# Feed-forward of an audio tower: the mixture for two examples in one piece, the biases by products with ones, gate and convolution pieces in other steps

**Profiler page.** One profiled execution on the slowest core, in us unless ns is written; L12 is line 12 of the kernel. 1 busy time (PEld: TensorE's weight loads), 2 busy tenths in 40 slices (PEclk: granted clock), 3 DMA queues, 4 the chain that ended last, 5 costly groups with the idle time before them and its releaser, 6 DMA issues.

```text
span 639.6 us, 18784 instructions
## 1 busy us (share of the span) xinstructions
PE 605.2 (95%) x5389; PEld 486.4 (76%) x5389; DVE 537.0 (84%) x1746; ACT 514.3 (80%) x1645; POOL 319.9 (50%) x553
## 2 busy tenths in 40 slices
PE   5998678999999999999999899999999999999997
PEld 2564335788888888888877688888888888988875
DVE  1689879999999999999987788888888888888663
ACT  2899737999999999999997577887777877887764
POOL 2336765987777777777785233333333233333120
PEclk9999857999999999999999999999999999999999
DMA  4420000000000000000000000000000000000001
GB/s 120 122 73 14 4 2 0 3 3 0 0 0 0 0 0 0 0 0 0 0 3 2 2 8 23 23 24 24 23 19 24 24 24 19 24 24 24 28 24 37
DMA packets 19903, 11.84 MB, mean 19 GB/s; under 512 B 10302, under 2 KB 19576, under 8 KB 19868
## 3 DMA queue, kind: packets, MB, share of 16 engines
q1 hardware_dynamic: 19310, 11.27, 6.5%
q10 hardware_dynamic: 558, 0.14, 0.1%
HBM read 5.15 MB, written 6.14 MB: 18 GB/s over the span
## 4 chain that ended last, share of the span: by engine, by line
PE 73%; DVE 8%; issue 2%; ACT 2%; DVEq 0%; POOL 0%; ACTq 0%; POOLq 0%
PE bank L1341 8%; PE bank L846 7%; PE bank L1293 7%; PE bank L958 6%; PE bank L1354 6%; PE bank L945 6%; PE bank L1317 5%; PE bank L1304 3%; PE bank L854 3%; PE bank L1327 3%; PE bank L1276 2%; PE bank L1315 2%; PE bank L884 2%; PE bank L861 2%; PE bank L1306 2%
## 5 line engine op out<-in xcount | busy, mean ns | idle before, releaser
L1162 POOL TENSOR_TENSOR kl<-kf,kh 125x768 f16<-125x768 f32 x64 | 105.1, 1642 | 9.4 <-POOL kh L1156 1.1
L1561 POOL TENSOR_TENSOR f_rstd<-f_vare,neg_half 125x1 f32<-125x1 f32 x64 | 35.9, 561 | 126.5 <-DVE f_vare L1480 126.3
L974 ACT ACTIVATE kf<-bank,ln 125x384 f32<-125x384 f32 x128 | 74.3, 582 | 10.5 <-PE bank L854 5.5
L979 ACT ACTIVATE qf<-bank,ln 128x375 f32<-128x375 f32 x128 | 73.5, 574 | 1.7 <-PE bank L861 0.3
L1156 POOL CAST kh<-kf 125x768 f16<-125x768 f32 x64 | 52.6, 822 | 41.2 <-ACT kf L974 41.0
L1405 ACT ACTIVATE f_prob<-bank,f_nmax 125x125 f32<-125x125 f32 x192 | 66.8, 357 | 1.8 <-DVE f_nmax L1476 1.3
L1032 DVE TENSOR_REDUCE mxk<-bank 125x6 f32<-125x384 f32 x128 | 65.3, 551 | 2.2 <-PE bank L846 0.8
L1032 DVE TENSOR_REDUCE mx_all<-bank 125x384 f32 (+1 forms) x128 | 67.0, 529 | 0.1
L1069 DVE TENSOR_REDUCE cbd<-bank 64x90 f32<-64x270 f32 x128 | 55.3, 432 | 0.9
L958 PE MATMUL bank<-w_vo,rnT 84*125 84x192 f32 x256 | 52.6, 328 | 1.8 <-ACT rnT L1020 1.8
L1354 PE MATMUL bank<-f_wp,f_mixT 128*125 128x192 f32 (+1 forms) x256 | 52.9, 328 | 0.5 <-ACT f_mixT L1395 0.5
(11 more groups left out here) (228 smaller groups left out, 2103.6 us busy)
## 6 DMA issues: line engine op xcount, KB each, us to landing
out<-h_all SPq DMA_DIRECT2D x64, 93.8 KB
xg<-in_x SPq DMA_DIRECT2D x16, 195.3 KB
f_w<-in_f_w SPq DMA_DIRECT2D x1, 304.0 KB
f_w<-in_f_w SPq DMA_DIRECT2D x2, 152.0 KB
wqk_a<-in_wq SPq DMA_DIRECT2D x1, 144.0 KB
wqk_a<-in_wk SPq DMA_DIRECT2D x1, 144.0 KB
wv_a<-in_wv SPq DMA_DIRECT2D x1, 144.0 KB
projb<-in_projb SPq DMA_DIRECT2D x1, 144.0 KB
```

What stands on the lines that cost most here:

```text
L974: nc.scalar.activation(kf[u % 2][:, half * HALF:(half + 1) * HALF], B_X[half][0:S, 0:HALF], ACT.Exp, bias=ln4[0:S, :]).then_inc(a["ek"], 1)
L979: nc.scalar.activation(qf[u % 4][:, 3 * half:3 * half + 3, 0:S], B_X[half][:, 0:3 * S].rearrange("p (n s) -> p n s", n=3), ACT.Exp, bias=l ...
L1162: nc.gpsimd.tensor_tensor(kl[(j - KQ) % 2][0:S, :], kf[(j - KQ) % 2][:, :], kh[(j - KQ) % 2][0:S, :], ALU.subtract).then_inc(g["kl"], 1)
```

**Old kernel.**

| | before |
|---|---|
| time, median of 3 runs | 641.83 us (640.97 to 642.0) |
| profiled execution, its own time | 641.4 us |
| profiled execution, span | 639.6 us |
| TensorE products / weight loads busy | 605.2 us (95%) / 486.4 us (76%) |
| VectorE / ScalarE / GpSimd busy | 537.0 us (84%) / 514.3 us (80%) / 319.9 us (50%) |
| mean granted clock of TensorE | 0.973 |

**Reference program.**

```python
gate = softmax(relu(x @ Wg1 + bg1) @ Wg2 + bg2)         # three experts
w_e = weights of the best two of the three, softmaxed again
q, k = split(x @ Wqk + bqk)                             # 3 experts x 64 each
for e in range(3):
    ve = x @ Wv[e] + bv[e]
    if e == 0:
        qe = conv3(qe) + conv_b                         # along the frames
    elif e == 1:
        ke, ve = concat(ke, glob), concat(ve, glob)     # masked away: 4 columns behind the 125
    ys[e] = softmax(mask(qe @ ke.T / 8)) @ ve           # causal
h = h + concat(ys[e] * w_e[e]) @ Wp + bp
```

**Patch.**

- The mixture runs once in two steps for two examples. Experts 0 and 1 of each example go to the upper and lower half of 125 columns of the bank as before; expert 2 of the even example goes to the upper half and expert 2 of the odd example to the lower half of a third 125 columns. One evacuation of 128 x 375 replaces two smaller ones per example. The output projection picks the wanted half by weights that are zero in the other half, for which `f_wp` gets a third block.
- The values get their bias as a 126th row (loaded once into the value tiles); the 126th row of the transposed probabilities is the softmax's sum times the weight, since the sum is now kept as a 126th column of the probabilities. The product with ones for the values' bias shrinks to the 32 columns of the gate's hidden layer and comes last in its group.
- The output's bias is a bf16 product of ones with the split bias ahead of the output projection, and `f_bparts` holds the output's bias in place of the values'.
- The output projection comes a step later (lag 15), the drain has 16 steps, the loop's body holds 16 steps.
- The three convolution pieces, the sum and reciprocal of the gate's softmax, GpSimd's `keep` and its `rstd` stand at other places in the step or in other steps.

```diff
--- before.py
+++ after.py
@@ -75,7 +75,7 @@
         f_wl = sb("f_wl", [128, 2, FW], f32r)
         f_bqk = sb("f_bqk", [128, 3])
         f_bparts = sb("f_bparts", [128, DIM + NH], bf16)
-        f_wp = sb("f_wp", [128, 2, DIM])
+        f_wp = sb("f_wp", [128, 3, DIM])
         f_wg2 = sb("f_wg2", [S, NE, NH + 1])
         less_b = sb("less_b", [3, 2])
         f_cw = sb("f_cw", [HD, 3])
@@ -108,7 +108,7 @@
         pdr = tmp("pdr", [KP, HX], f32r)
         headsb = tmp("headsb", [KB, HEADS * M], bf16)
         f_w = tmp("f_w", [128, 2, FW])
-        f_bvg = tmp("f_bvg", [3, DIM + NH])
+        f_bpg = tmp("f_bpg", [3, DIM + NH])
         y_all = tmp("y_all", [S, BATCH, NY])
         xg = [tmp(f"xg{i}", [S, G, FRAME]) for i in range(4)]
         heads = tmp("heads", [KB, HEADS * M])
@@ -149,9 +149,10 @@
             (bd[:, :], ins["bd"]), (causal[:, :], ins["causal"]),
             (f_w[:, 0, :], ins["f_w"][0:128, :]), (f_w[0:64, 1, :], ins["f_w"][128:DIM, :]),
             (f_w[64:128, 1, :], ins["f_w"][128:DIM, :]), (f_bqk[:, :], ins["f_bqk"]),
-            (f_bvg[:, :], ins["f_bvg"].broadcast_to([3, DIM + NH])),
+            (f_bpg[:, DIM:DIM + NH], ins["f_bvg"][:, DIM:DIM + NH].broadcast_to([3, NH])),
+            (f_bpg[:, 0:DIM], ins["f_bp"].broadcast_to([3, DIM])),
             (f_wp[:, 0, :], ins["f_wp"][0:128, :]), (f_wp[0:HD, 1, :], ins["f_wp"][128:DIM, :]),
-            (f_wp[HD:HD + 1, 1, :], ins["f_bp"]),
+            (f_wp[HD:128, 2, :], ins["f_wp"][128:DIM, :]),
             (f_wg2[:, :, :].rearrange("p e n -> p (e n)"), ins["f_wg2"].broadcast_to([S, NE * (NH + 1)])),
             (less_b[:, :], ins["less_b"]), (f_cw[:, :], ins["f_cw"]), (f_cb[:, :], ins["f_cb"]),
         ]
...
@@ -320,16 +321,16 @@
             att(i * 4 + j, j, i)
     for t in range(start // 4 * 4, start):
         att(t, t % 4, t // 4)
-    ramp = -(-FFN_SKEW // 8)
+    ramp = -(-FFN_SKEW // 16)
     if before is not None:
         before(start)
-    for t in range(8 * ramp):
+    for t in range(16 * ramp):
         both(start + t, t)
-    with eng.Fori(ramp, BATCH // 8) as i:
-        for j in range(8):
-            mix(i * 8 + j, j, i)
+    with eng.Fori(ramp, BATCH // 16) as i:
+        for j in range(16):
+            mix(i * 16 + j, j, i)
     for t in range(BATCH, BATCH + FFN_SKEW):
-        mix(t, t % 8, t // 8)
+        mix(t, t % 16, t // 16)
 
 
 def there(t, items):
...
@@ -1203,14 +1203,14 @@
 
 
     gprod = sb("f_gprod", [S, G, NE, NH + 1])
-    vv = [sb(f"f_v{i}", [S, DIM]) for i in range(8)]
+    veven, vodd = sb("f_veven", [SP, 8, DIM]), sb("f_vodd", [SP, 4, DIM])
     k01 = [sb(f"f_k01{i}", [128, G, S]) for i in range(2)]
     qk2 = [sb(f"f_qk2{i}", [128, G, S]) for i in range(2)]
-    prob = [sb(f"f_prob{i}", [S, NE, S]) for i in range(2)]
-    probT = [sb(f"f_probT{i}", [S, NE, S]) for i in range(2)]
...
+    ZS, ZT, VS, TL, TA, LG, SC, PT, MX, OT, OA = 1, 2, 6, 6, 8, 10, 12, 13, 14, 15, FFN_SKEW
+    N_SET = 14
+
+
+    CONV = ((0, TA), (1, TA + 1), (None, 0), (2, TA + 3))
     PASSES = [(0, f_wh, 0), (0, f_wl, 0), (2, f_wh, 0), (1, f_wh, 1), (1, f_wl, 1)]
 
     def zpart(n, u, s=slice(None)):
         return zTl[u][:, s] if n == 2 else zTh[u][:, n, s]
 
+    def value(k):
+        return vodd[:, k % 8 // 2, :] if k % 2 else veven[:, k % 16 // 2, :]
+
     def col(x):
         return x.rearrange("p (b n) -> p b n", n=1)
 
     def sync(sp):
+        for dst, n in ((veven, 8), (vodd, 4)):
+            src = bv[:, 0:DIM].rearrange("a (b n) -> a b n", b=1).broadcast_to([1, n, DIM])
+            sp.dma_start(dst[S:SP, :, :], src).then_inc(bv_in, 16)
+
         def step(t, j, i):
             b = t - OA
             if there(b, BATCH):
...
@@ -1295,15 +1305,20 @@
                 last.then_inc(p["score"], 1)
         def step1(t, j, i):
             b = t - MX
-            if there(b, BATCH):
-                if opening(b):
+            if (j - MX) % 2 and there(b, BATCH):
+                if isinstance(b, int) and b == 1:
                     pe.wait_ge(att_a["rnT"], BATCH)
+                    pe.wait_ge(bv_in, 32)
+                if due(b - 1):
+                    pe.wait_ge(a["mixT"], pairs(i, j, MX))
+                even, odd = value(j - MX - 1), value(j - MX)
                 pe.wait_ge(a["probT"], b + 1)
                 pe.wait_ge(a["v"], b + 1)
-                x, y = vv[(j - MX) % 8], probT[(j - MX) % 2]
-                nc.tensor.matmul(B_MIX[0:HD, 0:S], x[:, 0:HD], y[:, 0, :], start=True, stop=True)
-                nc.tensor.matmul(B_MIX[HD:128, 0:S], x[:, HD:128], y[:, 1, :], start=True, stop=True)
-                nc.tensor.matmul(B_MIX[0:HD, S:2 * S], x[:, 128:DIM], y[:, 2, :], start=True, stop=True)\
+                for n, x, y in ((0, even, probT[0]), (1, odd, probT[1])):
+                    nc.tensor.matmul(B_MIX[0:HD, n * S:(n + 1) * S], x[:, 0:HD], y[:, 0, :], start=True, stop=True)
+                    nc.tensor.matmul(B_MIX[HD:128, n * S:(n + 1) * S], x[:, HD:128], y[:, 1, :], start=True, stop=True)
+                nc.tensor.matmul(B_MIX[0:HD, 2 * S:3 * S], even[:, 128:DIM], probT[0][:, 2, :], start=True, stop=True)
+                nc.tensor.matmul(B_MIX[HD:128, 2 * S:3 * S], odd[:, 128:DIM], probT[1][:, 2, :], start=True, stop=True)\
                     .then_inc(p["mix"], 1)
             b = t - VS
             if there(b, BATCH):
@@ -1312,19 +1327,21 @@
                     pe.wait_ge(att_d["max"], 4 * BATCH)
                 if due(b):
                     pe.wait_ge(a["hid"], b)
-                nc.tensor.matmul(B_V[0:S, 0:DIM + NH], onesb[:, 0:S], f_bparts[:, :], start=True, stop=False)
                 for k, (x, w, r) in enumerate(PASSES):
-                    last = nc.tensor.matmul(B_V[0:S, 0:DIM + NH], zpart(x, u, s)[:, 0:S], w[:, r, 2 * DIM:FW],
-                                            start=False, stop=(k == len(PASSES) - 1))
-                last.then_inc(p["v"], 1)
+                    nc.tensor.matmul(B_V[0:S, 0:DIM + NH], zpart(x, u, s)[:, 0:S], w[:, r, 2 * DIM:FW],
+                                     start=(k == 0), stop=(k == len(PASSES) - 1), skip_group_check=True)
+                nc.tensor.matmul(B_V[0:S, DIM:DIM + NH], onesb[:, 0:S], f_bparts[:, DIM:DIM + NH], start=False, stop=True,
+                                 skip_group_check=True).then_inc(p["v"], 1)
         def step2(t, j, i):
             b = t - PT
             if there(b, BATCH):
                 if opening(b):
                     pe.wait_ge(att_d["rn"], BATCH)
+                if (j - PT) % 2:
+                    pe.wait_ge(a["probT"], b)
                 pe.wait_ge(d["prob"], b + 1)
                 for e in range(NE):
-                    last = nc.tensor.transpose(B_PT[0:S, e * S:(e + 1) * S], prob[(j - PT) % 2][:, e, :], ident[0:S, 0:S])
+                    last = nc.tensor.transpose(B_PT[0:SP, e * S:(e + 1) * S], prob[(j - PT) % 2][:, e, :], ident[0:S, 0:S])
                 last.then_inc(p["probT"], 1)
             b = t - TL
             s = (j - TL) % 4
@@ -1347,13 +1364,15 @@
             if there(b, BATCH):
                 if opening(b):
                     pe.wait_ge(att_d["h"], BATCH)
-                pe.wait_ge(a["mixT"], b + 1)
+                odd = (j - OT) % 2
+                if not odd:
+                    pe.wait_ge(a["mixT"], pairs(i, j, OT) + 1)
                 if due(b):
                     pe.wait_ge(d["out"], b)
-                for n, k in enumerate((128, HD + 1)):
-                    last = nc.tensor.matmul(B_OUT[0:S, 0:DIM], mixT[(j - OT) % 2][0:k, n, :], f_wp[0:k, n, :],
-                                            start=(n == 0), stop=(n == 1))
-                last.then_inc(p["out"], 1)
+                x = mixT[(j - OT) % 4 // 2]
+                nc.tensor.matmul(B_OUT[0:S, 0:DIM], onesb[:, 0:S], f_bparts[:, 0:DIM], start=True, stop=False)
+                nc.tensor.matmul(B_OUT[0:S, 0:DIM], x[:, odd, :], f_wp[:, 0, :], start=False, stop=False)
+                nc.tensor.matmul(B_OUT[0:S, 0:DIM], x[:, 2, :], f_wp[:, 1 + odd, :], start=False, stop=True).then_inc(p["out"], 1)
         return step, step1, step2
 
     def scalar(act):
@@ -1386,13 +1405,10 @@
                     nc.scalar.activation(k2[u][0:HD, :, :], src[HD:128], ACT.Identity, bias=f_bqk[HD:128, 2:3])\
                         .then_inc(a["tile"], 1)
             b = t - MX
-            if there(b, BATCH):
-                if opening(b):
-                    act.wait_ge(g["one"], 2)
-                act.wait_ge(p["mix"], b + 1)
-                x = mixT[(j - MX) % 2]
-                nc.scalar.activation(x[:, 0, :], B_MIX[:, 0:S], ACT.Copy)
-                nc.scalar.activation(x[0:HD, 1, :], B_MIX[0:HD, S:2 * S], ACT.Copy).then_inc(a["mixT"], 1)
+            if (j - MX) % 2 and there(b, BATCH):
+                act.wait_ge(p["mix"], pairs(i, j, MX) + 1)
+                nc.scalar.activation(mixT[(j - MX) % 4 // 2][:, :, :], B_MIX[:, 0:3 * S].rearrange("p (n s) -> p n s", n=3),
```

(109 more changed lines are left out.)

6 lines of the change are left out of this document (3 added, 3 removed).

**After the run.** Change in run time: -1.4%.

| | before | after |
|---|---|---|
| time, median | 641.89 us (640.97 to 642.0) | 632.19 us (631.95 to 633.71) |
| span of the profiled execution | 639.6 us | 630.0 us |
| TensorE products busy | 605.2 us (95%) | 592.2 us (94%) |
| VectorE / ScalarE / GpSimd busy | 537.0 / 514.3 / 319.9 us | 536.7 / 503.8 / 323.5 us |

The ratio after to before is 0.9857, with a 95% interval of 0.9839 to 0.9875: 9.7 us less. The forecast was 633.5 us with a range of 630 to 638.

A forecast was written before the change was run, and what follows sets the result against it. The prediction took TensorE's order of products to bound the feed-forward's steady stage. It summed 641.8 - 8.5 (mixture) - 1 (bias) + 1 = 633.5 us, range 630 to 638.

The forecast's parts named there:

- TensorE's order of products as the limit: Feed-forward's steady stage: TensorE busy 50 of 50 us, so time saved on VectorE (41.36) or ScalarE (40.22) is worth nothing.
- The way to be slower that the forecast named: Steady stage: pair's products do not overlap and output projection waits for evacuation; 0.1 us per step lost, near 647 us.
- The mixture's term: Mixture on TensorE: two examples take 0.77 us instead of 1.12, 0.17 us less per step, -8.5 us over about 50 steps.
- The bias term: Value and output projections: 224-column product (0.24 us) replaced by 32- and 192-column ones at 0.1 us each; counted -1 us.
- The moved convolution and gate pieces: Convolution and gate pieces: they move on engines that have slack, so no time was counted for them.
- The end: Kernel's end: one more short step, +1 to +2 us, and shorter tail steps from ScalarE's smaller evacuation, about -1 us.
- a step more: Kernel's end: output projection one step later adds a short step with a 0.65 us projection and an addition, +1 to +2 us.
- a shorter evacuation: Kernel's tail: ScalarE's smaller evacuation shortens the steps a little, for about -1 us.

**Why the forecast came out right, and which of its terms did not.**

**The main cause.** The kernel became 9.7 us faster (641.89 to 632.19 us) because the mixture runs once for two examples. With the mixture run in every step again and all else as changed, the kernel took 646.04 us, 13.9 us more than with pairs. In the steady stage this is 0.269 us per step, or 0.54 us for two examples.

**TensorE's order of products as the limit: right.** TensorE was busy for 50 of 50 us before and after at the full granted clock. One more 125-column product per pair made a step 0.100 us longer, and leaving out the 192-column bias product made it 0.110 us shorter. ScalarE's 10.5 us of saved work (514.3 to 503.8 us) did not set the pace: the run with the mixture in every step kept the single evacuation per pair and lost the whole gain. The way to be slower that the forecast named, an output projection that waits for that evacuation, did not show: from 500 to 520 us the chain of waits holds TensorE's products alone.

**The mixture's term, forecast at 0.17 us per step: right in its mechanism, too small in its size.** It counted 0.35 us per pair: the slot (the time of one 125-column product in TensorE's order) that the two third products share, 0.21, and the first product's 0.25 us once less, which is 0.14 more than a later product adds. Both are there: an extra product in one half cost 0.20 us per pair, and the chain has 0.25 us for each entry. Not counted here was the way out. Behind half-wide products the five passes of the value projection add 0.74 us, behind the full-wide scores 0.54. The change takes this way once in two steps, which saves another 0.20 us per pair and makes up the measured 0.54. The way in and the way out, 0.34 us per pair, are worth more than the slot. The scores are float32 products like the mixture, so a change of operand type to the value projection is in both figures. That the 0.34 us comes from the change of width is argued from where it stands in the chain; no run changes the width alone.

The Trainium skill, "TensorEngine Tiling (Array Packing)", Key Properties, says that changing the tiling mode drains TensorE, and that different tiles can load weights and multiply in parallel. The trace agrees with the first in that each change costs time, 0.14 us more at the way in and 0.20 us more at the way out; what TensorE does in that time no row shows. It agrees with the second: weight loads of the two halves start at 501.57 and 501.58 us and last 0.13 us each, and their products start 0.01 us apart.

**The bias term, forecast at -1 us in all: wrong in sign.** The old 224-column product stood right behind the mixture and showed 0.24 us in the chain. The forecast said that part of this was a change of weights behind the half-wide products, and gave -2 us if it went with the product and +3 us if it stayed with the next one; it counted -1. It stayed: with the 224-column product back in the changed kernel and no bias product in the output projection, that product added 0.10 us behind the scores and 0.24 us behind the mixture. So 0.14 us of it is the way out, which falls to whichever product comes next and is saved by the pairs, not by a shorter bias product. In that run a step was 0.085 us shorter and the kernel took 627.78 us, 4.4 us less than with the exchange. The output's product costs 0.110 us per step; the shorter product in the value projection gives back 0.06 us in a step without the mixture and nothing in a step with it, 0.025 on average.

**The moved convolution and gate pieces, forecast at nothing: nearly right for the steady stage, wrong for the opening.** Put back, they add 0.011 us per step. In the opening VectorE and GpSimd are on the chain of waits, and there, counted from attention's first output product, the scores of example 4 come 0.9 us later with the pieces put back. In the kernel before they came 2.05 us later than in the kernel after. The other 1.1 us is not settled by a run; in that profile the granted clock was 0.86 from 360 to 370 us, against 1.00 in the profile after.

**The end, forecast at 0 to +1 us: right as a sum.** From the scores of example 52 to the end of the span the kernel after takes 0.70 us more: 2.14 us more behind the scores of the last example and 1.44 us less ahead of them. The forecast's two parts, a step more and a shorter evacuation, were not measured apart.

**The sum.** In the kernel before, every step has the mixture, where the shorter product gives back next to nothing; so counted from there the bias products cost the full 0.110 us per step. Per step: +0.110 for the output's bias and -0.011 for the moved pieces make +0.099; the changed kernel with the mixture in every step was measured 0.097 us above the kernel before. The pairs then take off 0.269, together -0.170; measured -0.172. Over 48 steps that is -8.25 us, with -2.05 us in the opening and +0.70 us at the end: -9.6 us.

**Luck.** The forecast's own terms add up to 633.3 us, and it wrote 633.5. It came close because its errors cancelled. Over the 48 steps the pairs gave 12.9 us where it had 8.5, the bias products cost 5.3 us where it had a gain of 1, and the opening's 2 us were missing from it altogether.

**What to carry to other kernels.**

Where TensorE sets the pace, count the changes between full-wide and half-wide products as well as the products, and put half-wide work of several items into one visit with the same number of products for each half. In the chain of waits a product's share can hold the cost of the change before it. Before you book the share as a saving, look at what the same product adds behind another neighbour: here it was 0.10 us in one place and 0.24 us in the other. Look at the opening of a pipeline by itself, since engines with slack in the steady stage can be on its chain; and before you compare two profiles there, check that they were level ahead of it.

**What the runs showed that was not expected.**

- The two halves of the array take their products from the program without keeping step: with the order changed, a product of one half started at 503.28 us while one of the other half that stands ahead of it in the program started at 503.49 us. The whole reordering cost 0.026 us per step.
- One visit to half-wide products costs about 0.34 us beyond its own slots, the time of its products in TensorE's order (0.54 us per pair for mixing in every step, less 0.20 us for a slot): 0.14 at the way in and 0.20 at the way out in the chain of waits.
- Cutting a product of ones from 224 to 32 columns and moving it from the front of its group to the end gave back 0.06 us in a step where it had stood behind the scores and nothing where it had stood behind half-wide products. A 192-column product at the front of the output projection costs 0.110 us.
- The same code in front of the feed-forward layer ended up to 3.6 us apart between profiles: attention's first output product started at 119.94 us in one and at 123.54 us in another, with a granted clock from 100 to 110 us of 0.84 and 0.58.
